# One variance and one power for two row scales, the steps behind them one slot earlier, and the tap copies moved behind the last load

### Which function is being tuned?

```python
x = x + 0.5 * _L0_ffn_ref(_layernorm(x), w_real, w_imag, bias)     # first FFN
x = x + _L0_attn_ref(_layernorm(x), ...)                           # convolution over time, then an FFN with gelu
x = x + 0.5 * _L0_ffn_ref(_layernorm(x), w_real, w_imag, bias)     # second FFN
```

### What was edited?

The variance step of x1 writes two columns sets at once, v + EPS and v (1 + EPS) + EPS^2 (`x1_variances`), and one power over eight columns (`x1_power`) gives a and the whole scale of u. `v_variance`, its power and its four semaphore waits are gone. `u_coefs` makes the shift of u and the shift of the first normalisation from the powers, in slot j = 1. The copy of a into `alpha1` goes from DVE to ACT. On POOL the power stands between the multiplication and the addition of `weigh`. In slot j = 0, DVE aggregates the x1 statistics ahead of the coming group's statistics. The scales and shifts of u have two buffers. Every step from the making of u on is one slot earlier (-6 to -5, -7 to -6, -8 to -7, -9 to -8), so the last `pair_up` falls inside the slots. The four `copy_taps` stand together behind the last load of x.

```diff
@@ SP
             store(0, 0, 0)
-            copy_taps(0)
             for g in range(1, 4):
                 store(g, 0, g)
                 load(g, 0, g)
-                copy_taps(g)
...
             store(GROUPS - 4, QUADS - 1, 0)
             load(GROUPS - 4, QUADS - 1, 0)
+            for i in range(4):
+                copy_taps(i)
             for q in range(1, 4):
                 store(GROUPS - 4 + q, QUADS - 1, q)
@@ POOL
-                def weigh():
-                    t = Tile(g, quad, q, j, -7)
+                def weigh(between):
+                    t = Tile(g, quad, q, j, -6)
...
+                        between()
                         pool.wait_ge(u_weighted, t.n + 1)
                         pool.tensor_tensor(uring[:, t.j, :], uring[:, t.j, :], b1s[:, :], ALU.add).then_inc(u_done, 1)
+                        return
+                    between()
+
+                def x1_power():
+                    before = Tile(g, quad, q, j, -GT)
+                    if j == 0 and before.real:
+                        pool.wait_ge(x1_var, before.g + 1)
...
+                        first = U_RSTDS[before.q % 2]
+                        pool.tensor_tensor(va[:, first:first + 2, :].rearrange("p a j -> p (a j)"),
+                                           va[:, U_VARS:U_VARS + 2, :].rearrange("p a j -> p (a j)"), mhalf[:, :],
+                                           ALU.pow).then_inc(x1_rstd, 1)
...
-                    weigh()
-                before, after = Tile(g, quad, q, j, -GT), Tile(g, quad, q, j, GT)
-                if j == 0 and before.real:
-                    pool.wait_ge(x1_var, before.g + 1)
-                    power(va[:, 4, :], va[:, 3, :], x1_rstd)
+                    weigh(x1_power)
+                else:
+                    x1_power()
                 if j == 0 and after.real and not is_first(after.g):
                     x_power(after.g, after.q)
-                if j == 1 and before.real:
-                    pool.wait_ge(v_var, before.g + 1)
-                    power(va[:, 6, :], va[:, 5, :], v_rstd)
@@ ACT
-                t = Tile(g, quad, q, j, -9)
+                t = Tile(g, quad, q, j, -8)
                 if t.real:
                     pair_up(t)
-                t = Tile(g, quad, q, j, -8)
+                t = Tile(g, quad, q, j, -7)
...
-                t = Tile(g, quad, q, j, -6)
+                t = Tile(g, quad, q, j, -5)
+                if t.real and t.j == 0:
+                    act.wait_ge(x1_rstd, t.g + 1)
+                    act.activation(alpha1[:, bass.ds(4 * t.g, GT)], va[:, U_RSTDS[t.q % 2], :], ACT.Copy)\
+                       .then_inc(alpha_kept, 1)
                 if t.real:
                     act.wait_ge(u_coef, t.g + 1)
...
-            pair_up(Tile(GROUPS - 1, QUADS - 1, 3, GT - 1, 0))
@@ DVE
+            def x1_variances(g):
+
+                dve.wait_ge(x1_aggr, g + 1)
+                at_least(dve, x1_rstd, g)
+                dve.tensor_scalar(va[:, U_VARS, :], mv[:, 1, :, 1], EPS, None, ALU.add)
+                dve.tensor_scalar(va[:, U_VARS + 1, :], mv[:, 1, :, 1], 1.0 + EPS, EPS * EPS, ALU.mult, ALU.add)\
+                   .then_inc(x1_var, 1)
+
+            def u_coefs(g, q):
                 dve.wait_ge(x1_rstd, g + 1)
...
+                dve.scalar_tensor_tensor(out=ubias[:, q % 2, :], in0=mv[:, 1, :, 0], scalar=-1.0,
+                                         in1=va[:, rstd + 1, :], op0=ALU.mult, op1=ALU.mult).then_inc(u_coef, 1)
+                dve.scalar_tensor_tensor(out=beta1[:, bass.ds(4 * g, GT)], in0=mv[:, 1, :, 0], scalar=-1.0,
+                                         in1=va[:, rstd, :], op0=ALU.mult, op1=ALU.mult)
...
                 if j == 0:
                     following = after.real and not is_first(after.g)
+                    if before.real:
+                        aggregate(1, x1_bn, x1_aggr, before.g)
+                        x1_variances(before.g)
                     if following:
                         x_stats(after, [2, 3])
-                    if before.real:
-                        aggregate(1, x1_bn, x1_aggr, before.g)
-                    if following:
                         aggregate(0, x_bn, x_aggr, after.g)
-                    if before.real:
-                        variance(1, x1_aggr, x1_var, va[:, 3, :], before.g)
-                    drained(Tile(g, quad, q, j, -7))
+                    drained(Tile(g, quad, q, j, -6))
                     u_low_part(split)
...
                 elif j == 1:
+                    if before.real:
+                        u_coefs(before.g, before.q)
                     if after.real and not is_first(after.g):
                         x_shift(after.g, after.q)
-                    if before.real:
-                        v_variance(before.g, lambda: u_low_part(split))
-                    else:
-                        u_low_part(split)
-                    drained(Tile(g, quad, q, j, -7))
+                    drained(Tile(g, quad, q, j, -6))
+                    u_low_part(split)
```

More of the change, by code:

```diff
@@ L356, in build @@
         X_RSTD, X_SHIFT = (1, 8), (2, 9)
+        U_VARS, U_RSTDS = 3, (5, 10)
         DRAIN = TILES - 7
@@ L640, in power @@
             def power(dst, src, done):
-                pool.tensor_tensor(dst, src, mhalf[:, :], ALU.pow).then_inc(done, 1)
+                pool.tensor_tensor(dst, src, mhalf[:, 0:GT], ALU.pow).then_inc(done, 1)
             def x_power(g, q):
@@ L687, in weigh @@
                             .then_inc(u_weighted, 1)
+                        between()
                         pool.wait_ge(u_weighted, t.n + 1)
                         pool.tensor_tensor(uring[:, t.j, :], uring[:, t.j, :], b1s[:, :], ALU.add).then_inc(u_done, 1)
+                        return
[4 more added lines that the diff above has]
+                        pool.wait_ge(x1_var, before.g + 1)
+                        if not is_first(before.g):
+                            pool.wait_ge(alpha_kept, before.g)
+                        at_least(pool, u_norm, 4 * (before.g - 1))
+                        first = U_RSTDS[before.q % 2]
+                        pool.tensor_tensor(va[:, first:first + 2, :].rearrange("p a j -> p (a j)"),
+                                           va[:, U_VARS:U_VARS + 2, :].rearrange("p a j -> p (a j)"), mhalf[:, :],
+                                           ALU.pow).then_inc(x1_rstd, 1)
                 draining = isinstance(g, int) and g >= GROUPS
@@ L1279, in _ @@
                                           op0=ALU.mult, op1=ALU.subtract), "mlow")
-            def v_variance(g, meanwhile):
-                dve.wait_ge(x1_rstd, g + 1)
[L1285 to L1297, removed]
-                at_least(dve, u_norm, 4 * g)
-                dve.wait_ge(v_var0, 3 * g + 3)
-                dve.tensor_tensor(va[:, 7, :], va[:, 4, :], va[:, 6, :], ALU.mult)
-                dve.tensor_tensor(ubias[:, :], beta1[:, bass.ds(4 * g, GT)], va[:, 6, :], ALU.mult)\
-                   .then_inc(u_coef, 1)
+            def x1_variances(g):
[5 more added lines that the diff above has]
+            def u_coefs(g, q):
+                dve.wait_ge(x1_rstd, g + 1)
+                at_least(dve, u_norm, 4 * (g - 1))
+                rstd = U_RSTDS[q % 2]
+                dve.scalar_tensor_tensor(out=ubias[:, q % 2, :], in0=mv[:, 1, :, 0], scalar=-1.0,
+                                         in1=va[:, rstd + 1, :], op0=ALU.mult, op1=ALU.mult).then_inc(u_coef, 1)
+                dve.scalar_tensor_tensor(out=beta1[:, bass.ds(4 * g, GT)], in0=mv[:, 1, :, 0], scalar=-1.0,
+                                         in1=va[:, rstd, :], op0=ALU.mult, op1=ALU.mult)
             def zt_low_part(t):
@@ L1363, in slot @@
                 elif j == 1:
+                    if before.real:
+                        u_coefs(before.g, before.q)
                     if after.real and not is_first(after.g):
                         x_shift(after.g, after.q)
-                    if before.real:
-                        v_variance(before.g, lambda: u_low_part(split))
-                    else:
-                        u_low_part(split)
-                    drained(Tile(g, quad, q, j, -7))
-                else:
-                    if j == 2 and before.real:
-                        u_coefs(before.g)
-                    drained(Tile(g, quad, q, j, -7))
+                    drained(Tile(g, quad, q, j, -6))
+                    u_low_part(split)
+                else:
+                    drained(Tile(g, quad, q, j, -6))
                     u_low_part(split)
```

17 lines of the change are left out of this document (10 added, 7 removed).

### What did one profiled run look like?

One profiled execution on the slowest core, in us unless ns is written; L12 is line 12 of the kernel. 1 busy time (PEld: TensorE's weight loads), 2 busy tenths in 40 slices (PEclk: granted clock), 3 DMA queues, 4 the chain that ended last, 5 costly groups with the idle time before them and its releaser, 6 DMA issues.

```text
span 2078.0 us, 34662 instructions
## 1 busy us (share of the span) xinstructions
PE 1893.0 (91%) x12416; PEld 1185.6 (57%) x12416; DVE 1390.8 (67%) x2456; ACT 918.9 (44%) x1509; POOL 970.0 (47%) x690
## 2 busy tenths in 40 slices
PE   7866677589966999999999999999999999999999
PEld 6433333267645576665756657475665757656574
DVE  4777899867884667656566665657666566665663
ACT  3555677855654243332433424253342424433250
POOL 0665777654443353443535434353543425444351
PEclk9988999889987999999999999999999999999999
DMA  7154233249994223143232323323132232313321
GB/s 254 61 220 177 110 121 122 69 136 283 262 348 119 56 62 67 51 77 97 62 62 57 76 57 78 82 62 63 56 78 65 74 77 62 70 48 77 76 41 41
DMA packets 282956, 210.63 MB, mean 101 GB/s; under 512 B 193058, under 2 KB 227490, under 8 KB 280995
## 3 DMA queue, kind: packets, MB, share of 16 engines
q1 hardware_dynamic: 282788, 208.35, 36.0%
HBM read 103.97 MB, written 66.56 MB: 82 GB/s over the span
## 4 chain that ended last, share of the span: by engine, by line
PE 75%; DVE 9%; DMA 5%; issue 5%; POOL 2%; ACT 2%; SPq 1%; DVEq 0%; ACTq 0%; POOLq 0%
PE psum L1888 32%; PE psum L1844 28%; PE psum L1751 8%; DMA arena<-in_x 3%; PE psum L1802 3%; PE psum L1793 1%; PE psum L1714 1%; DVE bn L1173 1%; DVE arena L1335 1%; DVE bn L1343 1%; PE psum L1811 1%; DVE ring L1389 1%; SPq L496 1%; DVE taps L1307 1%; POOL arena L662 1%
## 5 line engine op out<-in xcount | busy, mean ns | idle before, releaser
L1888 PE MATMUL psum<-arena 128*128 128x512 f16 x3072 | 668.3, 379 | 0.0
L1844 PE MATMUL psum<-arena 128*128 128x256 f16 x5376 | 599.5, 274 | 43.7 <-DMA arena<-taps 33.3
L1844 PEld LDWEIGHTS psum<-arena 128*128 128x128 f16 x5376 | 525.8, 98 | 120.7 <-issue 45.7
L1888 PEld LDWEIGHTS psum<-arena 128*128 128x128 f16 x3072 | 300.3, 98 | 355.9
L1751 PE MATMUL psum<-m_parts,taps 128*128 128x512 f16 x1536 | 354.1, 386 | 80.3 <-DVE taps L1307 78.7
L766 POOL TENSOR_SCALAR arena<-ring,sc 128x512 f16<-128x512 f32 x192 | 297.9, 1563 | 158.5 <-ACT ring L1016 153.1
L642 POOL TENSOR_TENSOR va<-va,mhalf 128x4 f32<-128x4 f32 x79 | 86.7, 1101 | 546.4 <-DVE va L1166 530.5
L1751 PEld LDWEIGHTS psum<-m_parts,taps 128*128 128x128 f16 x1536 | 149.4, 99 | 259.4 <-issue 95.6
L1030 ACT ACTIVATE ring<-psum 128x256 f32<-128x256 f32 x96 | 36.8, 383 | 362.9 <-PE psum L1844 352.6
L1609 DVE SCALAR_TENSOR_TENSOR arena<-ring,sc,arena 128x512 f16<-128x512 f32 x192 | 177.5, 924 | 11.8 <-POOL arena L766 11.8
L766 POOL TENSOR_SCALAR arena<-spare,sc 128x512 f16<-128x512 f32 x64 | 99.2, 1562 | 182.5 <-ACT spare L1016 180.5
(11 more groups left out here) (193 smaller groups left out, 2423.1 us busy)
## 6 DMA issues: line engine op xcount, KB each, us to landing
arena<-in_x SPq DMA_DIRECT2D x16, 1024.0 KB, 9.8
x_scratch<-arena SPq DMA_DIRECT2D x16, 1024.0 KB, 4.3
taps<-taps_copies SPq DMA_DIRECT2D x64, 256.0 KB, 4.1
y_scratch<-arena SPq DMA_DIRECT2D x32, 512.0 KB, 6.0
arena<-y_scratch SPq DMA_DIRECT2D x15, 1024.0 KB, 5.8
arena<-x_scratch SPq DMA_DIRECT2D x15, 1024.0 KB, 5.5
out<-arena SPq DMA_DIRECT2D x15, 1024.0 KB, 4.4
taps<-taps_copies SPq DMA_DIRECT2D x64, 128.0 KB, 4.4
```

What stands on the lines that cost most here:

```text
L1844: last = pe.matmul(chain(p), w1_sb[i][:, a, k, p * P:(p + 1) * P], gt[:, 4 * i + 2 * b + k, :], start=start and n == 0, stop=stop and n == ...
L1888: last = pe.matmul(bank(4 + j % 2), hid[:, a, hc, j * P:(j + 1) * P], w2_sb[:, b, hc, :], start=(p == 0 and not lower and n == 0), stop=(p ...
```

### What were the times without the change?

| what | us |
| --- | --- |
| median of three timed executions | 2082.71 (2082.7 to 2084.4) |
| the profiled execution, its own time | 2079.76 |
| span of the profiled execution, first to last instruction | 2078.0 |
| PE busy in the span | 1893.0 |
| DVE busy in the span | 1390.8 |
| POOL busy in the span | 970.0 |
| ACT busy in the span | 918.9 |

### Faster or slower?

Change in run time: -0.99%.

The change made the kernel faster: median 2061.39 us (2061.25 to 2062.32, four runs) against 2083.56 for the kernel before in the same series (2082.7 to 2084.98), a ratio of 0.9901 [0.9889, 0.9913], so 18 to 23 us gained. The profiled execution took 2061.25 against 2079.76, its span 2059.4 against 2078.0: 18.5 us and 18.6. The stages are compared in these two executions. The forecast was 2062.4, a gain of 20.3. The time is right, but the terms of its sum are not all right.

The account below looks back on a forecast made before the run. Loads of x queued behind four-engine tap copies, then DVE's group pace, bound the first FFN; afterwards the copies bind the convolution's start. 22.9 gained there minus 2.65 cold clock gives 20.3 us: 2062.4, range 2053 to 2073, chance 0.70.

Parts of the forecast that it names:

- The four waits for x: First FFN: DVE's statistics of a coming group waited four times for loads behind tap copies; 31.3 us go.
- the pace of a group: First FFN: DVE saves 2.0 us and adds 0.6, net 1.2 less a group of 18.03; 1.0 taken.
- the allowance for POOL: Slot j = 0: POOL's addition behind the power may hold L1314; group bounds 2.8 us less to 1.3 more.
- Rival 3: First FFN: POOL's addition holds DVE twice, 1.27 us each; group grows about 1.4 to 19.4, total 2089; chance 0.08.
- the cold clock: Convolution's start: PE idles before it, so its first 5.3 us run at half speed, costing 2.65 us.
- 1 (copies don't bind): Convolution's start: copies run side by side or much faster, so it begins 49.6 us earlier, total 2033; chance 0.10.
- 2 (a power holds DVE): First FFN: `u_coefs` and L1314 wait for powers, some 1.6 us a group; 2.7 us gained, total 2080; chance 0.07.
- the third case below: What would hold if VectorE and GpSimd lock their shared port pair for a whole instruction, a power included.

Follow-up runs that it names:

- sixteen engines: Kernel after the change, with each tap copy cut into 16 pieces as slowest dimension instead of 4, same bytes: 2037.36 us, ratio 0.9791.

### Why was the prediction right, and where it was not?

**Right: what was late, and what replaced it.** The four waits for x were the copies' doing; they went. The copies took the predicted place: 84.5 us from the load's issue to their end (316.92 to 401.44) where 85.7 were forecast, then 10.5 us to the first matmul where 10.6 were. PE idles between, as foreseen. The whole gain at 411.91 hangs on when the copies start: with the addition first they are issued 10.2 us earlier, and `inside` begins 10.1 us earlier.

**Wrong: the pace of a group, the mis-sized term.** I took 1.0 us less; it measured 18.03 - 17.87 = 0.16. Over eleven groups that is 9 us, the reason why the store went out at 315.70 instead of 307.2. What failed is the allowance for POOL, which asked only whether `u_low_part`, with two inputs, would meet the moved addition. The power does end when that step is due, as I took it, and in nine groups of ten the step passes; then the addition holds the next one, of one input and four columns, for 1.23 - 0.15 = 1.08. I had not counted a step with one input among those that can be held. Rival 3's new hold behind the power thus came once in a group, not twice: it took back the saving and no more.

**Luck in the same term.** The addition put ahead of the power gives the full 1.2 that I had counted for the removed and added steps, but not by these steps alone. The first row is from the kernel before, the others from the run with the addition first:

```profile
318.92 1.23 DVE L1184 SCALAR_TENSOR_TENSOR va<-mv,va 128x4 f32<-128x4 f32 x1
```

```profile
260.95 0.66 DVE L1308 SCALAR_TENSOR_TENSOR ubias<-mv,va 128x4 f32<-128x4 f32 x1
261.60 0.15 DVE L1198 SCALAR_TENSOR_TENSOR va<-mv,va 128x4 f32<-128x4 f32 x1
```

Before, the shift of the coming group (L1184) was held in every group as well, by POOL's multiplication; afterwards it (L1198) takes 0.15, and 1.08 us that my sum did not have are gone. Against that the multiplication holds the first step of `u_coefs` (L1308), which takes 0.5 more than I counted, and the four `u_low_part` of a group take 0.98 on average instead of 0.87, behind 0.17 more idle time: 0.5 + 0.44 + 0.17 = 1.1 us back. The two cancel, so 1.2 came out.

**Missed: a term outside the sum.** The loop's turns gave 5.1 us that no row ahead of the change pointed to. They hang on DVE's list. Small ones: the cold clock cost 1.5 instead of 2.65, and between the first blocks and the first product matmul another 1.1 are given back. Of these, 0.2 is the view (PE's own timeline begins the old `inside` at 427.73, where the chain of the earlier trace rows has 427.93); the rest is small beside the scatter of that stretch, which lasts 214.1 to 218.0 us over the twelve traces.

**The sum, remade.** 16.0 at `inside` - 1.5 cold - 1.1 that remains = 13.4 at the first product matmul (641.99 to 628.61); + 5.1 in the turns = 18.5, the difference of the two executions. The forecast had 22.9 - 2.65 = 20.3. So the forecast of time came out right partly because a gain that I had not seen covered most of one that did not come.

**Also off.** SP did not stand at the copies but at the third store behind them; nothing else hung on it. All u were packed for `states` at 383.90, not 373, by the same pace; behind the copies this cost nothing.

**The rivals.** 1 (copies don't bind) is refuted for this kernel, but it is what sixteen engines make of it: 2037 measured, where it gave 2033. 2 (a power holds DVE) would have made a group 0.6 us longer; it got shorter. The kernel after shows it directly as well, in its drain: two two-input steps of 512 columns lie wholly inside an eight-column power and take their ordinary time.

```profile
365.75 2.02 POOL L703 TENSOR_TENSOR va<-va,mhalf 128x8 f32<-128x8 f32 x1 [4.46 <-DVE va L1303]
```

```profile
366.30 0.69 DVE L1338 TENSOR_TENSOR taps<-taps,b1s 128x512 f32<-128x512 f32 x1
366.91 0.72 DVE L1325 TENSOR_TENSOR taps<-taps 128x512 f16<-128x512 f32 x1
```

With the earlier trace rows that refutes it. (The prediction's words on "the third case below" belong to this second one.) The power is the one that waits: it began while a two-input step of DVE's (L1335, 365.58 to 366.26) was running and took 2.02 instead of 1.65. 3 as above; the group stayed under the 18.9 us at which it decides.

### What carries over to other kernels?

A DMA that is moved out of a wait has to be priced where it lands; and before moving it, ask how many engines its pattern gets, since that alone was worth more here than the move (0.9865 against 0.9963). Where two engines hold each other up, one step's place in the other's order can be worth as much as the steps that a change saves: 1.07 us a group for the place of one addition. And a time that comes out right proves no term of the sum: compare the stages one by one, those that the change doesn't touch too.

### What was not expected of the hardware?

- A step with one input and four columns was held by a whole 512-column addition: the variance step of x took 1.23 us beside POOL's addition and 0.15 without it, in the experiment with the addition first. The Trainium skill, "SBUF — State Buffer", section "Who interferes with whom", lists this operation among those that can take the ports shared with GpSimd; the row agrees.
- PE's granted clock fell to half in seven of the ten groups of the kernel after, in the one shown behind a gap of 2.85 us, and the pace did not follow it. Two windows, the group and the fall in it:

```profile
297.78:315.70 17.92, 14.40 (x65) 6.97 (x66) 16.07 (x35) 13.95 (x22) 13.95 (x10) 0.90 0.36 118
305.00:308.00 3.00, 3.00 (x10) 1.04 (x9) 3.00 (x8) 2.29 (x5) 2.92 (x3) 0.55 0.11 41
```

  The three groups with a clock of 1.00 lasted 17.73 to 17.87, the seven with 0.90 17.72 to 18.03. The two longest (18.02 and 18.03) have their like at the same places of the run with the addition first, 16.97 twice where most groups last 16.65 to 16.80, and there the clock stayed at 1.00. So PE had room to spare.
- Fifty-one instructions on one engine, far ahead of a loop, change the cost of its turns by 4 us in five, though none of them runs in it: a turn is dear when two loads of instructions begin within half a microsecond of each other.
- An eight-column power on POOL did not hold two-input steps of DVE's that ran inside it (0.69 and 0.72 us), but was itself held by one that ran when it began (2.02 instead of 1.65).
